# A residual stack of four graph layers: dense parts taken out of the gaps between stages and added to the rounds of three stages

### Which function is being tuned?

```python
edge_index = jnp.stack([src, dst])
x = _layernorm(x + L0(x, edge_index))   # edge MLP, segment_max
x = _layernorm(x + L1(x, edge_index))   # LSTM step, two GCN convolutions, linear
x = _layernorm(x + L2(x, src, dst))     # three layers, each as below
x = _layernorm(x + L3(x, edge_index, edge_weight))  # two GCN convolutions
...
# L2, three times:
fwd = _left_norm_agg(x, src, dst, inv_out, N)
bwd = _left_norm_agg(x, dst, src, inv_in, N)
h = jnp.concatenate((x, fwd, bwd), axis=1)
x = h @ W + b
```

### What does the change do?

Nothing is computed between the stages any more, apart from what is left of the dense lane before the last conv_pair. conv_last of graph layer 1 issues two parts a round instead of one, and the first two way_phases five instead of four. The other stages keep their numbers.

```diff
-        FILL = [0, 7, 7, 7, 7, 7, 7, 7, 8 * DENSE_REST, 0]
+        FILL = [0, 0, 0, 0, 0, 0, 0, 0, 8 * DENSE_REST, 0]
...
-                lambda: conv_last(tab_y, CO["norm1"], CO["self1"], "L1_W23", "L1_b23", tab_z, x0, 1),
-                lambda: back_phase(x0, 0, x1, 1), lambda: way_phase(x0, 0, x1, 4),
-                lambda: back_phase(x1, 1, x2, 1), lambda: way_phase(x1, 1, x2, 4),
+                lambda: conv_last(tab_y, CO["norm1"], CO["self1"], "L1_W23", "L1_b23", tab_z, x0, 2),
+                lambda: back_phase(x0, 0, x1, 1), lambda: way_phase(x0, 0, x1, 5),
+                lambda: back_phase(x1, 1, x2, 1), lambda: way_phase(x1, 1, x2, 5),
                 lambda: back_phase(x2, 2, x3, 1, resid=x0), lambda: way_phase(x2, 2, x3, 4, resid=x0),
```

### What does the profiler show before the change?

One profiled execution on the slowest core, in us unless ns is written; L12 is line 12 of the kernel. 1 busy time (PEld: TensorE's weight loads), 2 busy tenths in 40 slices (PEclk: granted clock), 3 DMA queues, 4 the chain that ended last, 5 costly groups with the idle time before them and its releaser, 6 DMA issues. The chain is left out here.

```text
span 4647.6 us, 54828 instructions
## 1 busy us (share of the span) xinstructions
PE 3314.1 (71%) x12193; PEld 1928.6 (41%) x12193; DVE 3098.6 (67%) x9461; ACT 2337.6 (50%) x4535; POOL 2276.2 (49%) x2314
## 2 busy tenths in 40 slices
PE   6577777777766488777669888977777677766543
PEld 3233433343333244354446444544444334444332
DVE  6888888888454466577877665665558665656554
ACT  4444444343555266666764555555555444455443
POOL 0076600000663677553536673756635444347777
PEclk9788888888888799898889999998889877788766
DMA  0000000000111444465536453644336433234422
GB/s 16 16 16 19 17 13 13 13 13 14 32 32 31 86 125 124 112 165 154 130 95 175 93 111 70 164 106 96 86 89 170 100 88 84 71 94 130 120 82 68
DMA packets 498827, 375.92 MB, mean 81 GB/s; under 512 B 82032, under 2 KB 444561, under 8 KB 498520
## 3 DMA queue, kind: packets, MB, share of 16 engines
q1 hardware_dynamic: 429370, 258.50, 20.1%
q0 software_dynamic: 69248, 115.07, 11.9%
HBM read 209.04 MB, written 167.45 MB: 81 GB/s over the span
## 5 line engine op out<-in xcount | busy, mean ns | idle before, releaser
L1226 POOL DMA_INDIRECT got_rows<-tab_x,ix_src_row x392 | 413.6, 1055 | 302.2 <-issue 300.4
L1226 POOL DMA_INDIRECT got_rows<-tab_x,ix_dst_in_s x294 | 306.8, 1043 | 299.1 <-issue 257.8
L1226 POOL DMA_INDIRECT got_more<-tab_back,ix_src_end x294 | 299.4, 1018 | 267.2 <-PE bank L1289 187.7
L398 DVE TENSOR_TENSOR b_dense_lstm<-b_dense_lstm 128x500 f32<-128x500 f32 (+1 forms) x129 | 88.0, 682 | 510.2 <-ACT b_dense_lstm L393 498.4
L1256 DVE TENSOR_TENSOR_SCAN sums<-same,sums,bank 128x512 f32<-128x512 bf16 x264 | 337.0, 1276 | 135.4 <-issue 87.9
L393 ACT ACTIVATE b_dense_block<-bank,b_L_b 128x500 f32<-128x500 f32 x416 | 278.1, 676 | 214.2 <-PE bank L385 213.5
L274 PE MATMUL bank<-ident,out_rows_dense_block 125*128 125x125 f32 x832 | 167.8, 368 | 281.5 <-DVE out_rows_dense_block L354 271.5
L1522 PE MATMUL bank<-ident,got_rows 128*128 128x128 f32 x400 | 128.2, 344 | 336.5 <-DVE sums L1256 307.4
L393 ACT ACTIVATE b_dense_gcn<-bank,b_L_b 128x500 f32<-128x500 f32 x208 | 140.6, 676 | 352.6 <-PE bank L424 202.3
L1050 POOL COPY part<-rec 128x160 f32 x10 | 3.2, 318 | 602.2 <-DVE rec L1024 579.3
L274 PEld LDWEIGHTS bank<-ident,out_rows_dense_block 125*128 125x128 f32 x832 | 135.8, 194 | 342.4 <-issue 330.4
(11 more groups left out here) (385 smaller groups left out, 9885.9 us busy)
## 6 DMA issues: line engine op xcount, KB each, us to landing
dense_rows<-in_x SPq DMA_DIRECT2D x104, 250.0 KB
same<-same_d SPq DMA_DIRECT2D x200, 128.0 KB, 4.6
tab_x<-out_rows_b SPq DMA_DIRECT2D x100, 256.0 KB, 2.7
resid<-tab_x SPq DMA_DIRECT2D x100, 256.0 KB, 3.5
out<-out_rows_dense_last SPq DMA_DIRECT2D x100, 250.0 KB
tab_x<-out_rows_a SPq DMA_DIRECT2D x75, 256.0 KB, 5.9
tab_back<-out_rows_a SPq DMA_DIRECT2D x75, 256.0 KB, 3.5
resid<-tab_z SPq DMA_DIRECT2D x50, 256.0 KB, 3.2
```

What stands on the lines that cost most here:

```text
L1226: nc.gpsimd.indirect_dma_start(out=dst[:, q * D:(q + 1) * D], out_offset=None, in_=tab, in_offset=bass.IndirectOffsetOnAxis(ap=ids[:, i * ...
```

### How long did it take before?

| | before |
|---|---|
| median of 3 runs | 4646.92 us (4645.14 to 4650.16) |
| profiled execution | 4649.36 us, span 4647.6 us |
| PE (TensorE) busy | 3314.1 us, 71% |
| DVE (VectorE) busy | 3098.6 us, 67% |
| ACT (ScalarE) busy | 2337.6 us, 50% |
| POOL (GpSimd) busy | 2276.2 us, 49% |

### What did the forecast say?

It took the interleaving of the serial dense chain with sparse rounds, not the gathers, to set the way stages' pace. Way stages +148, graph-1 stage +52, bare rounds -90, gaps -56 gave +54 us: 4701 us, range 4645 to 4755.

### Did it help?

The kernel now needs 2.1% more time.

The changed kernel took 4744.74 us (median of 4 runs, 4742.18 to 4745.44) against 4646.03 us for the kernel before, measured beside it: a ratio of 1.0212, 95% interval 1.0194 to 1.0229. It is slower by 99 us. The profiled execution has a span of 4743.7 us (4647.6 before).

The account below looks back on a forecast made before the run.

Parts of the forecast that it names:

- Gaps hide most of their parts: Seven gaps between stages: GpSimd waits for stores there, hiding most of 49 parts; emptying returns about 8 us each, 56 us.
- The way stages go at the pace of the dense chain: First two way stages: interleaving with dense blocks, not gathers, sets the pace; 28 added parts at 2.65 us, 74 us each.
- The stated rival: Filled stages: idle time swallows added parts at about 1.3 us each instead of 2.4; -34 us, 4613 us; faster 0.12.
- its pace of 11.9 us a round before: First two way stages: a round took 11.9 us before and would take 14.6 us with five parts.
- 29 parts in the last graph-1 stage: Last graph-1 stage: a part brings VectorE 1.5 us or more, estimated 1.8, so 52 us added.
- The last way stage ends bare: Last way stage: its final 9.5 of 28 rounds run without dense parts, about 65 us instead of 154, 90 us less.

### Why was the prediction right, and which term was too small?

It forecast slower with 0.81, at 4701 us in a range of 4645 to 4755; measured 4744.74 us. The sign and most of the mechanism held, the size came out at 99 us and not 54.

**Main cause.** The change put 85 parts of the dense lane (the background work for nodes without edges) into rounds of three stages where, with the gaps left as they were, they cost 2.6 to 3.2 us each, 247.0 us in all. It took 49 of them out of gaps, where they had cost about 1.2 us each, and 36 out of the last way stage, where they had cost about 2.5. With two parts a round in the last graph-1 stage and five in the first two way stages, and the gaps left as they were, the kernel already took 4724.49 us against 4637.48 beside it (ratio 1.0182, 1.0165 to 1.0199); emptying the gaps as well brings the ratio to 1.0212 (1.0194 to 1.0229).

The two intervals just overlap, so what emptying adds isn't clear of the noise, while the cost of the filled rounds is. With the gaps alone emptied, and their 49 parts left to the last way stage at up to six a round, the kernel took 4743.03 us for the same reason: it gained 20.2 us up to that stage and lost 114.2 in it, 2.3 us a part.

In the trace the account of the change is: the three filled stages +247.0 us (86.0, 88.3 and 72.7), the back stages beside them -8.1, the emptied gaps -52.2, the last way stage -88.2, the rest -2.4; together +96.1 us, which is the difference of the spans (4743.7 and 4647.6). The terms depend on the order in which the two halves of the change are made. With the gaps emptied first, those 20.2 us are 0.5 us a part, and filling the rounds then cost 203.2 us in the three stages (79.2, 63.7 and 60.3), 2.4 us a part. In either order a part costs more in a round than in a gap.

- **Gaps hide most of their parts; VectorE can start 8 us sooner at each of seven starts, and 56 us come back.** VectorE did start sooner. It began on the gathered rows 8.1 us after the first gather in the mean of the seven starts instead of 17.8. Near the forecast came also what the gaps gave back with the rounds filled: 52.2 us for the six gaps ahead of the last way stage, 42 parts, by two kernels that differ only in the gaps. But the same gaps emptied with the old rounds kept gave back only 20.2 us, though VectorE began as early (7.3 us in the mean), because the dense blocks then met the first way stage at another part (+18.6 us). So the agreement of 52.2 with 56 is in part luck, as the forecast had no term for where the blocks fall.
- **The way stages go at the pace of the dense chain; 74 us more for each.** Right in sum with five parts in these two stages alone: 86.7 and 58.6 us, 145.3 against 148. With the graph-1 stage changed too it was 88.3 and 72.7, 161, and with all gaps empty 63.7 and 60.3, 124. The stated rival, that idle time in the rounds takes up the fifth part at 1.3 us, is refuted by the 2.6 us a part. What the forecast missed is that the two stages didn't start from the same pace: they took 334.4 and 364.7 us before, and 416.7 and 417.1 after, so its pace of 11.9 us a round before held for the first alone.
- **29 parts in the last graph-1 stage cost 1.8 us each, 52 us.** This is the term that was mis-sized, and it measured 86.0 us, 3.0 a part (79.2 us, 2.7 a part, with the gaps empty). The estimate took VectorE's added work as the price, as if a stage whose VectorE is busy 78% were limited by it. That work was 1.2 us a part, less than the 1.5 assumed. The stage took 210.2 us without dense parts (in a single run), 224.6 with one a round and 311.4 with two: the first hid in idle time (TensorE's mean granted clock rose with it from 0.74 to 0.84, and the runs don't part the two), the second did not, and VectorE's busy share fell from 78% to 69% in the changed kernel. What grew was waiting. TensorE waited 74.2 us for tiles of the sparse work and 5.8 for dense ones with one part a round, and 0 and 109.8 us with two. Each engine runs sparse and dense work in one fixed order: in one stretch TensorE stood 4.85 us for a dense copy that ScalarE had behind the sparse layer norm, and VectorE then 4.46 us for sparse rows that TensorE had behind the dense product. TensorE's mean granted clock, 0.84 before and 0.80 after in this stage, isn't the cause: with two parts there and full gaps it was 0.84 and the stage still 86.0 us longer.
- **The last way stage ends bare and gives back 90 us.** Right: 88.2 us (467.9 to 379.7). Its last dense product begins at 4142.08 us, and from there to the next stage's first gather it is 69 us, where 65 were forecast for the bare rounds.

So of the 42 us by which the account exceeds the forecast of +54, the graph-1 term makes 34 and the first way stage 14; the other terms together take back about 6. The back stages had no term in the forecast.

The Trainium skill, "Perfetto Trace Analysis", Optimization Strategy, says that a kernel with several regimes may gain by interleaving them, and advises to find the gaps on the engine in question and the semaphore and instruction that end them. The runs agree with the first half up to a point: in the graph-1 stage the first interleaved part a round cost 0.5 us and the second 3.0. The trace agrees with the second half: by busy share the stage had room (VectorE 78%, TensorE 65%), and the list of TensorE's waits shows that the second part left none.

### What carries over to other kernels?

Background work belongs first where a stage waits for memory anyway, as between a stage's last store and the next stage's first gathered rows: a part cost 0.5 to 1.2 us there and 2.2 to 3.2 in the filled rounds. A background part that hides at one a round says nothing about the second: price it by adding one and reading the stage's length. In the last graph-1 stage the second part added 34.5 us of work to VectorE and 86 us to the stage, as engines that run in fixed order wait for each other. And when a chain is cut into parts among rounds, choose the cut so that the foreground round falls into the chain's longest wait, and compare the same cut before and after a change.

### What did the runs show that was not expected?

The place of the cut alone is worth about 33 us in a stage of about 350. The first two way stages of the second graph, with four parts a round in five kernels that differ elsewhere, took 364.7 to 367.8 us when they began at part 0 or 4 of a dense block, 353.0 to 357.9 at part 1 or 5, 331.5 to 334.4 at part 2 or 6, and 346.8 to 349.3 at part 3 or 7. Taking two parts less in the first gap changed no work, but the first way stage went from 334.4 to 367.8 us and the second from 364.7 to 331.5, and in all the kernel was faster than before, 4615.34 against 4640.67 us (ratio 0.9947, 0.993 to 0.9963): conv_last, the back stages and the last way stage were also shorter, by 9.8, 11.9 and 12.6 us. How much of those comes from the cut and how much from the two parts was not tried. With five parts a round the cut moves through all places of a block, so the first way stage lost the good cut it had. In the changed kernel the two stages are as good as equal, 416.7 and 417.1 us, and the first rose more (82.3 against 52.4 us) because it had been the shorter one.

TensorE's granted clock went with the cut: 0.93 and 0.94 of full speed in the two quick stages, 0.86 and 0.87 in the slow ones. There TensorE stood 4.9 us in the mean in each block for the dense layer norm (2.2 in the quick ones), and it could go on at the lower level. The eight turns of the dense rows, in a slow stage after a wait of 4.82 us (first line) and in a quick one after 0.42 us (second line); the third number from the end is the granted clock:

```profile
2720.18:2722.10 1.92, 1.92 (x10) 1.92 (x11) 0.44 (x1) 0.83 (x2) 1.61 (x2) 0.50 0.59 128
...
2715.80:2716.90 1.10, 1.10 (x11) 1.10 (x12) 1.10 (x2) 1.10 (x3) 0.80 (x2) 1.00 0.53 70
```

They took 1.90 us at 0.50 and 1.05 us at 1.00. The Trainium skill, "TensorE: Matmul & The Clock Gate", What's actually happening, says that the engine runs at either 1.2 or 2.4 GHz, by how busy it has been; the two rows agree with the two levels, and the values between are means over a stretch. A good cut thus comes with a shorter wait and with a higher clock, and the runs don't part the two.
